# Layer 1's part 0 packed on the chip, negated maxima transposed on TensorE, values products two chunks at a step

### What does this kernel compute?

```python
h = tok(x)                                   # moving averages, then a product with W and a bias
h = h + L0_attn(layernorm(h))
h = h + L0_ffn(layernorm(h))                 # top-1 of 8 experts, computed densely and masked
h = h + L1_attn(layernorm(h))
h = h + L1_ffn(h)                            # int8 quantized product
...
def L1_attn(x):
    q, k, v = split(x @ Wqkv.T)              # heads: (b, 16, 750, 16)
    q = cos * q + rotate_half(q) * sin
    k = cos * k + rotate_half(k) * sin
    scores = einsum('bhqd,bhkd->bhqk', q, k) / sqrt(16)
    scores = where(causal, scores, -inf)
    return softmax(scores) @ v @ Wo.T
```

### What was edited?

Layer 1's part 0 no longer passes through DRAM: `high1`, `rest1`, `mid1`, `low1` and `copies1` spread its three bf16 parts over six columns per element, in the room of `parts`, and `pack1` transposes them on PE in eight steps of eight heads. Parts 1 and 2 of layer 1 get the rows of their negated maxima by `shiftpe` instead of `shift` and a transfer. A `values` step takes two chunks of 125 keys, after both are there, instead of one. The ring of `probs` has 7 chunks instead of 6; to make room, the token weights and their bias share its last chunk and the ones lie in a weight's place. Durations and priorities of the scheduler are new, so the order of steps on every engine is too; `apply` of some norms moves between ACT and DVE.

```diff
-PIECES = (((0,), (1,), (2,)), ((0, 1, 2),), ((0, 1, 2),))
+PIECES = ((), ((0, 1, 2),), ((0, 1, 2),))
...
-RING = 6
+RING = 7
...
-BY_VECTOR = {(0, 0), (0, 1), (0, 2), (1, 0), (2, 0), (3, 0)}
-SHIFTED_BY_PE = {(0, 0), (0, 1)}
+BY_VECTOR = {(0, 1), (0, 2), (1, 0), (1, 2), (2, 0), (3, 0), (4, 0)}
+SHIFTED_BY_PE = {(0, 0), (0, 1), (1, 1), (1, 2)}
...
+        for t in blocks_of(0):
+            add(("high1", t), ("qktok", t))
+            add(("rest1", t), ("high1", t))
+            add(("mid1", t), ("rest1", t))
+            add(("low1", t), ("mid1", t))
+            add(("copies1", t), ("high1", t))
+        for half in range(2):
+            for t in blocks_of(0):
+                for w in range(2):
+                    add(("pack1", w, half, t), ("low1", t), ("copies1", t))
+        values_of(1, 0)
...
-            def values(s, layer, p, g, k):
+            def values(s, layer, p, g, pair):
+
+                for k in (2 * pair, 2 * pair + 1):
+                    await_probs(layer, p, g, k)
+                for k in (2 * pair, 2 * pair + 1):
+                    sum_values(layer, p, g, k)
...
+            def pack1(s, w, half, t):
+                pe.wait_ge(s_low1, t + 1)
+                pe.wait_ge(s_copied1, t + 1)
+                take(pe, s)
+                for k in range(H // 2):
+                    h = half * (H // 2) + k
+                    cols = grown1[t][w][:, h % KC * (H // KC) + h // KC].rearrange("p d s -> p (d s)")
+                    last = nc.tensor.transpose(low_view(s)[0:KROWS, k * 128:k * 128 + TB], cols, identb[0:TB, 0:TB])
+                filled(last, s)
...
+            def high1(s, t):
...
+                copy(grown1[t][0][:, :, :, 0:2], exact[:, 0].broadcast_to([TB, H, DH, 2]))
+                copy(grown1[t][1][:, :, :, 2:4], exact[:, 1].broadcast_to([TB, H, DH, 2])).then_inc(s_high1, 1)
...
+            def low1(s, t):
+                dve.wait_ge(s_mid1, t + 1)
+                r = qr[:, t, :].rearrange("p (w h d) -> p w h d", w=2, h=H)
+                v.tensor_tensor(grown1[t][0][:, :, :, 3], r[:, 0], grown1[t][0][:, :, :, 5], ALU.subtract)
+                v.tensor_tensor(grown1[t][1][:, :, :, 0], r[:, 1], grown1[t][1][:, :, :, 5], ALU.subtract).then_inc(s_low1, 1)
```

More of the change, by code:

```diff
@@ L84 @@
 BANKS = MBANKS + DBANKS
-SEARCH = ("max", "shift", "pack", "shiftpe")
-BY_VECTOR = {(0, 0), (0, 1), (0, 2), (1, 0), (2, 0), (3, 0)}
-SHIFTED_BY_PE = {(0, 0), (0, 1)}
+SEARCH = ("max", "shift", "pack", "pack1", "shiftpe")
+BY_VECTOR = {(0, 1), (0, 2), (1, 0), (1, 2), (2, 0), (3, 0), (4, 0)}
+SHIFTED_BY_PE = {(0, 0), (0, 1), (1, 1), (1, 2)}
 PRODUCTS = ("turn", "tok", "xt", "qk", "v", "ao", "wo", "logit", "mask", "w1", "w2", "qktok", "qt", "ffn", "bias1",
@@ L138, in max_work @@
 def max_work(layer, r, u):
-    _, _, together, _, n = UNITS[r][u]
-    return [("PE", together * n / 2200 + 0.06 * (together > 1)),
-            ("DVE", together * n / 960 + 0.07 + 0.9 * (u == len(UNITS[r]) - 1))]
+    i, _, together, k0, n = UNITS[r][u]
+    masked = together == 1 and k0 + n == (i + 1) * TB
+    return [("PE", n / 2300 if together == 1 else together * (n + TB) / 2250),
+            ("DVE", together * n / 960 + 0.07 + 0.06 * masked + 1.08 * (u == len(UNITS[r]) - 1))]
 WORK = {
@@ L154 @@
     "copies": [("POOL", 1.2)], "pack": lambda w, g: [("PE", 0.45), (("ACT", "DVE")[w], (0.9, 0.6)[w])],
+    "pack1": lambda w, half, t: [("PE", 0.45), (("ACT", "DVE")[w], (0.9, 0.6)[w])],
+    "high1": [("ACT", 1.3)], "rest1": [("DVE", 1.0)], "mid1": [("ACT", 1.65)], "low1": [("DVE", 2.1)], "copies1": [("POOL", 1.2)],
     "shiftpe": [("PE", 0.5), ("ACT", 0.9)],
@@ L158 @@
     "v": [("PE", 0.96), ("ACT", 0.3)], "max": max_work, "shift": [("PE", 0.15), ("ACT", 0.9)],
-    "scores": score_work, "values": lambda layer, p, g, k: [("PE", 0.69 if queries_of(p, k) == TP else 0.44)],
+    "scores": score_work, "values": lambda layer, p, g, j: [("PE", sum(queries_of(p, 2 * j + i) for i in range(2)) * 0.00175 + 0.22)],
     "sums": [("ACT", 0.28)],
@@ L170 @@
 TABLE = 1.3
-LINE = 2.8
-HOP = 0.1
+LINE = 3.4
+HOP = 0.15
 ISSUE = 0.65
@@ L178 @@
 CROWDED = 4.0
-MOVE = {"out": lambda layer, w, p, piece: 1.1 + 0.35 * len(PIECES[p][piece]), "store": lambda p: 2.0, "storelast": lambda t: 1.0,
+MOVE = {"out": lambda layer, w, p, piece: 0.75 + 0.45 * len(PIECES[p][piece]), "store": lambda p: 2.0, "storelast": lambda t: 1.0,
         "loads": lambda: 6.5, "loads2": lambda: 4.5,
         "strips": lambda layer, w, p, piece: 0.62 * len(strips_of(w, p, piece))}
[L183 to L193, removed]
@@ L195 @@
-FROM = {"scan": 4.7, "prepare": 10.0, "picks": 0.0, "b2": 90.0, "bias1": 80.0, "rhs": 160.0, "w2": 30.0}
+FIRST = {("ao", 0): 382, ("ao", 0, 0): -28, ("ao", 0, 1): 42, ("ao", 0, 2): 140, ("ao", 1): 86,
+         ("ao", 1, 0): -97, ("ao", 1, 1): -173, ("aolast", 4): -15, ("apply", 0): 74, ("apply", 0, 0): -3,
+         ("apply", 0, 1): 39, ("apply", 0, 2): 50, ("apply", 1, 0): 70, ("apply", 1, 1): -54,
+         ("apply", 1, 2): -30, ("apply", 2, 0): 82, ("apply", 2, 1): -92, ("apply", 2, 2): 9, ("apply", 3, 0): 2,
+         ("apply", 3, 1): -18, ("apply", 3, 2): 185, ("apply", 4, 0): -22, ("apply", 4, 1): -134,
+         ("applylast", 4): -57, ("applylast", 5): -75, ("copies", 0): -400, ("copies", 1): -60,
+         ("copies1", 0): 2, ("copies1", 1): 186, ("ffn", 0): 128, ("ffn", 1): 15, ("ffnlast", 4): 7,
+         ("ffnlast", 5): -8, ("high1", 0): 60, ("high1", 1): 13, ("logit", 0): 25, ("logit", 1): -84,
+         ("logit", 2): 5, ("low", 0, 0): -65, ("low", 0, 1): 123, ("low", 1, 0): -20, ("low", 1, 1): 60,
+         ("low0", 0): 156, ("low0", 1): -30, ("low1", 0): 56, ("low1", 1): -53, ("mask", 0): 110,
+         ("mask", 2): -142, ("max", 0): 46, ("max", 0, 0): 16, ("max", 0, 1): -70, ("max", 0, 3): -29,
+         ("max", 0, 4): -44, ("max", 0, 5): 75, ("max", 0, 6): -14, ("max", 0, 7): 72, ("max", 1): -119,
+         ("max", 1, 0): 25, ("max", 1, 1): 62, ("max", 1, 2): 38, ("max", 1, 3): -52, ("max", 1, 4): -65,
+         ("max", 1, 5): 26, ("max", 1, 6): -87, ("max", 1, 7): 120, ("mid", 0, 0): 12, ("mid", 0, 1): 1,
+         ("mid", 1, 0): 41, ("mid", 1, 1): -26, ("mid0", 0): -51, ("mid0", 1): -23, ("mid1", 0): -18,
+         ("mid1", 1): -170, ("out", 0): 566, ("out", 0, 0): -40, ("out", 0, 1): 79, ("out", 1, 0): 18,
+         ("out", 1, 1): -60, ("pack", 0): -127, ("pack", 0, 0): 118, ("pack", 0, 1): -52, ("pack", 0, 2): 90,
+         ("pack", 0, 3): -16, ("pack", 1): -465, ("pack", 1, 0): 100, ("pack", 1, 1): -89, ("pack", 1, 2): 44,
[3 rows of a table added]
+         ("qktok", 3): -55, ("qktok", 4): 28, ("qktok", 5): 43, ("qt", 0): -9, ("qt", 1): -131,
+         ("qtlast", 4): -14, ("qtlast", 5): 80, ("quant", 0): 37, ("quant", 1): -140, ("quantlast", 4): 32,
+         ("quantlast", 5): -207, ("rest1", 0): -197, ("rest1", 1): 23, ("scores", 0): 5, ("scores", 0, 0): -32,
+         ("scores", 0, 1): 22, ("scores", 0, 2): 2, ("scores", 1): -244, ("scores", 1, 0): 20,
+         ("scores", 1, 1): 12, ("scores", 1, 2): -30, ("shift", 0): 217, ("shift", 0, 4): 37,
+         ("shift", 0, 5): 40, ("shift", 0, 6): 62, ("shift", 0, 7): -183, ("shift", 1): 558,
+         ("shift", 1, 2): -44, ("shift", 1, 3): -72, ("shift", 1, 4): 2, ("shift", 1, 5): 54,
+         ("shift", 1, 6): -95, ("shift", 1, 7): 33, ("shiftpe", 0, 0): -27, ("shiftpe", 0, 2): -10,
+         ("shiftpe", 0, 3): 3, ("shiftpe", 1, 0): 67, ("shiftpe", 1, 1): 66, ("stats", 0): -416,
+         ("stats", 0, 0): -13, ("stats", 0, 1): -75, ("stats", 0, 2): 65, ("stats", 1): -632,
+         ("stats", 1, 0): -33, ("stats", 1, 1): -10, ("stats", 1, 2): 12, ("stats", 2): -532,
+         ("stats", 2, 0): -49, ("stats", 2, 1): 72, ("stats", 2, 2): -65, ("stats", 3): -69, ("stats", 3, 0): 24,
+         ("stats", 3, 1): 26, ("stats", 3, 2): 45, ("stats", 4): -480, ("stats", 4, 0): -97,
+         ("stats", 4, 1): -37, ("statslast", 4): -15, ("statslast", 5): 113, ("store", 0): -3, ("store", 1): -29,
+         ("storelast", 4): -49, ("storelast", 5): 155, ("strips", 0): 515, ("strips", 0, 0): 200,
+         ("strips", 0, 1): -19, ("strips", 1, 0): 9, ("strips", 1, 1): -38, ("sums", 0, 0): 82,
+         ("sums", 0, 1): 83, ("sums", 0, 2): -38, ("sums", 1, 0): -212, ("sums", 1, 1): -22, ("sums", 1, 2): -77,
+         ("tok", 0): -50, ("tok", 1): -2, ("tok", 2): -92, ("turn", 0): -14, ("turn", 0, 0): 5,
+         ("turn", 0, 1): 18, ("turn", 0, 2): -75, ("turn", 1): -161, ("turn", 1, 0): 17, ("turn", 1, 1): 13,
+         ("turn", 1, 2): 63, ("turnlast", 4): -78, ("turnlast", 5): -60, ("v", 0): -494, ("v", 0, 0): 3,
+         ("v", 0, 1): -1, ("v", 0, 2): -53, ("v", 0, 3): -20, ("v", 0, 4): 22, ("v", 0, 5): 35, ("v", 1): 79,
+         ("v", 1, 0): 111, ("v", 1, 1): -99, ("v", 1, 2): -72, ("v", 1, 3): -89, ("v", 1, 4): -14,
+         ("v", 1, 5): -108, ("values", 0): -15, ("values", 0, 0): 20, ("values", 0, 1): -20,
```

(96 more changed lines are left out.)

55 lines of the change are left out of this document (31 added, 24 removed), and 11 rows, old and new, of the table FIRST.

### What does the profiler show before the change?

How to read it: one execution, slowest core, us unless ns; L and a number is a source line. 1 busy time by engine, 2 the same in 40 slices (tenths; PEclk the granted TensorE clock), 3 DMA queues, 4 the chain that set the end, 5 groups by cost and what they waited for, 6 DMA issues and landing times. The chain is left out here.

```text
span 304.0 us, 6256 instructions; the slowest of 8 cores (298.0 to 304.0 us)
## 1 busy us (share of the span) xinstructions
PE 265.1 (87%) x2276; PEld 178.9 (59%) x2276; DVE 220.3 (72%) x675; ACT 176.1 (58%) x319; POOL 62.8 (21%) x125
## 2 busy tenths in 40 slices
PE   1968998999999999999788898699698999999932
PEld 1727886666567565666467477466566565755411
DVE  4568769998979997413555993599775999897265
ACT  8648756678657555796234343556354875577811
POOL 9251003321141130321004000331011320120120
PEclk9999999999999999999959999999879999999995
DMA  5000585880000000000037026100450001000101
GB/s 173 32 0 2 167 239 124 197 304 1 2 3 1 3 3 0 4 0 0 2 101 187 17 103 159 50 0 0 154 156 4 2 1 37 0 3 1 37 0 34
DMA packets 13638, 17.48 MB, mean 58 GB/s; under 512 B 1978, under 2 KB 11432, under 8 KB 13608
## 3 DMA queue, kind: packets, MB, share of 16 engines
q1 hardware_dynamic: 13188, 16.99, 19.8%
q10 hardware_dynamic: 420, 0.10, 0.1%
HBM read 12.38 MB, written 4.61 MB: 56 GB/s over the span
## 5 line engine op out<-in xcount | busy, mean ns | idle before, releaser
L1156 ACT ACTIVATE probs<-st 125x500 f32<-125x500 f32 x168 | 92.0, 588 | 46.4 <-PE st L886 45.0
L1431 DVE CUSTOM_DVE_ANT_0 bank<-bank,causal 125x500 f32<-125x500 f32 (+1 forms) x128 | 76.9, 627 | 6.6 <-PE bank L855 6.3
L855 PE MATMUL bank<-kp,qp 96*125 96x250 bf16 (+1 forms) x384 | 69.7, 274 | 2.2 <-DVE mx L1431 1.1
L886 PE MATMUL st<-qp,kp 99*125 99x250 bf16 (+1 forms) x384 | 62.7, 270 | 4.3 <-ACT probs L1156 2.5
L1300 POOL TENSOR_SCALAR_AFFINE_SELECT probs<-probs 125x500 f32<-125x500 f32 x48 | 30.6, 639 | 159.7 <-ACT probs L1156 159.7
L855 PEld LDWEIGHTS bank<-kp,qp 96*125 96x125 bf16 x384 | 43.4, 138 | 23.8 <-DVE mx L1431 7.6
L904 PE MATMUL acc<-probs,va 125*17 125x250 f32 (+1 forms) x768 | 53.0, 356 | 0.7 <-ACT probs L1156 0.5
L886 PEld LDWEIGHTS st<-qp,kp 99*125 99x125 bf16 x384 | 39.4, 139 | 20.2 <-ACT probs L1156 13.6
L1434 DVE TENSOR_REDUCE mx<-bank 125x1 f32<-125x250 f32 (+2 forms) x88 | 41.6, 484 | 6.6 <-PE bank L859 4.3
L1101 ACT ACTIVATE xt<-bank 128x500 f32<-128x500 f32 (+4 forms) x24 | 13.0, 541 | 25.5 <-PE bank L775 16.2
L1393 DVE TENSOR_TENSOR res<-bank,res 125x256 f32<-125x256 f32 x20 | 8.4, 421 | 24.4 <-PE bank L966 16.5
(11 more groups left out here) (174 smaller groups left out, 371.0 us busy)
## 6 DMA issues: line engine op xcount, KB each, us to landing
qp<-spread SPq DMA_DIRECT2D x30, 125.0 KB, 2.9
kp<-spread SPq DMA_DIRECT2D x30, 125.0 KB, 3.0
spread<-parts SPq DMA_DIRECT2D x8, 375.0 KB, 4.0
w<-in_w SPq DMA_DIRECT2D x2, 512.0 KB, 8.9
w_qvk<-in_wqvk SPq DMA_DIRECT2D x1, 768.0 KB, 7.0
w_qkv<-in_wqkv SPq DMA_DIRECT2D x1, 768.0 KB, 10.6
spread<-parts SPq DMA_DIRECT2D x6, 125.0 KB, 3.1
w_o<-in_wo SPq DMA_DIRECT2D x2, 256.0 KB, 9.0
```

The source lines that it names most:

```text
L855: last = mm(o[0:TB, j * n + k:j * n + k + w], qp[0:KROWS, p, h0 + j, i % BP * TB:(i % BP + 1) * TB], kp[layer][0:KROWS, (k0 + k) // TP, h0 ...
L886: last = mm(st[n % SBANKS][0:TB, j * nq:(j + 1) * nq], kp[layer][:, kb // BP, h, kb % BP * TB:(kb % BP + 1) * TB], qp[:, p, h, TP - nq:TP] ...
L1156: nc.scalar.activation(probs[:, chunk % RING, half * 500:(half + 1) * 500], st[n % SBANKS][0:TB, 0:500], ACT.Exp, scale=scale).then_inc(s_ ...
L1431: ins = v.tensor_tensor_reduce(o[0:TB, 0:n], o[0:TB, 0:n], causal[:, SPLIT * TB - n:SPLIT * TB], 1.0, NEG, ALU.add, ALU.max, to)
```

### How fast was the old version?

| | before |
|---|---|
| time, median of 3 runs | 307.61 us (306.98 to 308.97) |
| profiled execution, its own time | 306.0 us |
| its span (slowest core, core 7) | 304.0 us |
| spans of the 8 cores | 298.0 to 304.0 us |
| PE busy | 265.1 us (87%) |
| PEld busy | 178.9 us (59%) |
| DVE busy | 220.3 us (72%) |
| ACT busy | 176.1 us (58%) |
| POOL busy | 62.8 us (21%) |
| values products (L904) busy on PE | 53.0 us in 768 instructions |

### What happened to the run time?

The kernel now needs 2.0% more time.

The kernel after takes 312.99 us (median of 4 runs, 311.33 to 313.52) against 307.71 us before: 1.0205 of it, 95% interval 1.0156 to 1.0254. It became slower by 2%, where 299 us had been forecast.

The account below looks back on a forecast made before the run. The prediction took TensorE's instructions and stalls as the bound from first to last scores: -1 us for products and -7.5 us for stalls and clock, so 307.6 - 8.5 is about 299 us, range 291 to 306.

Parts of the forecast that it names:

- What bounds the kernel: From first to last scores TensorE sets the pace; its own instructions and stalls are what the change can move.
- Values products joined two chunks at a step: Values products on TensorE: joining saves 0.13 to 0.2 us for each of 48 pairs, about -7 us.
- Added transposes: On TensorE: 8.8 us for 64 `pack1` and 64 `shiftpe` transposes, less 1.7 us and near 1 us removed: +6 us.
- all products together: TensorE's joined values products and added transposes, summed: -1 us.
- the 1.7 us taken off for the old transposes of part 0: On TensorE: transposes of part 0 that the change removes, subtracted from the cost of the added ones.
- The wait for the maxima's transfer: TensorE's 1.49 us wait for negated maxima, ahead of the clock's fall around 216 to 224 us, goes: -1.5 us.
- The clock: TensorE's two falls to about 0.6 of full clock may go, costing up to 3.1 and 3.4 us.
- the one at 216 us: Clock fall around 216 to 224 us, costing up to 3.1 us; probably goes with the wait on the maxima's transfer.
- the one at the border of the layers: Clock fall around 152 to 160 us, costing up to 3.4 us; perhaps an even chance to go.
- stalls and clock: TensorE's waits and falls of its granted clock, together counted as -7.5 us.
- The other side: VectorE paces the sweeps, transposes and growing of part 0 lie on the path, dips only move: about 313 us; slower 0.09.

### Why was the prediction wrong?

The main cause of the slowdown is TensorE's clock. The changed kernel leaves TensorE waiting for VectorE and ScalarE for 1 to 2 us at a time, around 141, 183, 246 and 293 us of its profile; behind each of these stretches the granted clock fell from 1.00 to 0.50. On core 0 the first three falls cost 13.6 us of clock time, against 6.5 us on the slowest core of the kernel before, and the one at the end 8.8 us, against 3.8 us. Over the eight cores the lost clock (span times one minus the mean granted clock) rose from 10.1 to 21.2 us in the profiled executions; over the others it was 9.8 to 12.9 us before and 16.4 to 17.8 us after. When products of no use were put into those waits, with all other steps in place, the changed kernel fell from 313.0 to 302.9 us and its lost clock to 5.9 us. The same treatment took the kernel before from 307.3 to 301.5 us. By the means of their executions the two are 0.983 and 0.983 of before: with the clock held, the 2% are gone.

The page "TensorE: Matmul & The Clock Gate" of the Trainium skill (Part 1: The HAM clock gate, and Terms) says that the clock gate has two states, 1.2 and 2.4 GHz, and puts the penalty at the time in the lower state times one minus its share. The trace agrees on the levels: the granted clock is 0.50 within a fall and 1.00 ahead of it, and the same 16 transposes took 1.91 us in a fall and 1.08 us at full clock. As a price of the end time the rule came out too high here: where products were put into the waits of the changed kernel, 15.3 us less lost clock (21.2 to 5.9) went with 11.1 us less mean span (309.2 to 298.1), those products included.

Step by step:

- *What bounds the kernel.* That TensorE's own instructions and its stalls are what the change can move held, for the clock and for the products: taking one chunk of keys a step again cost 9.7 us.
- *Values products joined two chunks at a step, -7 us.* Right. With one chunk a step the mean span grew by 7.2 us at equal lost clock.
- *Added transposes, +6 us, and all products together -1 us.* Not contradicted in the sum: with the clock held in both kernels the mean spans of the profiled executions differ by 0.2 us, waits and fillings included. Nothing measured the +6 us by itself. One of its terms mixes two clocks: the 1.7 us taken off for the old transposes of part 0 was read in a fall, and eight of the same kind at full clock take 1.04 us. Sending the negated maxima by transfer again, instead of by transposes, cost 12.1 us, with 7.5 us of waits for the transfers and 6.1 us more lost clock.
- *The wait for the maxima's transfer, -1.5 us.* Right for that wait; it is gone. But the step counted only waits that leave. TensorE's idle time went from 38.9 to 41.0 us, as waits for VectorE and ScalarE took the place of the two that went.
- *The clock, about -6 of the -7.5 us for stalls and clock.* This is the step that failed. It took a fall as the consequence of one named wait, and so expected the fall to go with that wait (probably for the one at 216 us, with even chances for the one at the border of the layers); the sum then counted both almost in full (3.1 and 3.4 us), and none that could come. In its place the lost clock rose by 11.1 us in the profiled executions. The fall at 216 us, which four of the eight cores had, did go, but one of the same size, 3.4 us, stands on all eight at 243 to 254 us, where TensorE waited 1.39 us for the negated maxima of part 2. By windows of 1 us on every core, each had lost 1.7 to 3.4 us at the border of the layers; after the change seven of the eight lost about 5 us there. In the first scores of layer 1's part 0, six cores had lost 1.7 to 3.4 us, of which the core that the prediction read shows nothing; after the change all eight lost about 5 us there. And the fall at the end went from about 4 to about 9 us on five cores. The earlier start of part 0 was real: its first product of the search came at 173 us before (core 7) and at 156 us after (core 2). But growing part 0 then fell on VectorE and ScalarE while layer 0 still needed them, and TensorE waited there, by the trace.
- *The other side, 313 us.* The time came out there, and one of its reasons, that the falls only move, is near the truth: they moved and grew. Its main reason, that VectorE holds the pace and the joined products turn into waits, was not it; joining was worth 7.2 us. That the growing of part 0 lies on the path fits the waits ahead of the first fall, but no run priced it.

What stays open: which of the parts makes which fall. Each part undone by itself moved all the steps or waits around it and made the kernel slower (9.7, 12.1 and 11.8 us), and the old priorities made it slower by 32.7 us. That the growing of part 0 makes the first fall is read from the trace; with part 0 sent through DRAM again no core lost clock between 140 and 155 us, but the order around it had changed too. Why the last fall comes early on five cores and late on three is open as well.

### What carries over to other kernels?

Where TensorE sets the pace, count a wait twice: its own length, and the clock time that may be lost behind it; and after a change of order count the falls anew, since removing the wait ahead of one says nothing of the next. To learn whether a difference is work or clock, fill the waits of both kernels with products into an unused place, in unchanged order, and compare those: here a 2% loss became no difference. An undone part that costs time shows that the part fits its order, not that the order with it is better than the old one.

### What did the runs show of the hardware?

The two falls of the kernel before that the prediction read, and the four late ones of the kernel after, followed waits of TensorE that were each no longer than 2.0 us, with shorter ones close to them. Falls are not the same on all cores of one execution: in the kernel after, three cores kept a mean clock of 0.941 to 0.946 and took 307.2 to 307.9 us, the others, at 0.922 to 0.927, took 308.8 to 311.7 us, with the same program. Ahead of the last products core 0 and core 2 show the same waits (0.52, 0.26, 0.46 and 1.09 us); on core 0 the clock fell at 294 us, on core 2 it held until 298 us. As the time is that of the slowest core, a fall that only some cores have counts in full: in each of the four executions of the kernel after the slowest core had a mean clock of 0.922 to 0.930. And 182 products without use, some 12 us of TensorE's time by the 1.45 us that 22 of them took, made a kernel 10.1 us faster.
